# Opening two stages inside the ones before them, and fetching four tables' parts in one transfer

### What is the reference?

```python
x = x + 0.5 * moe0(ln(x))        # 32 experts, 4 of them per token, and a shared expert
x = x + attn0(ln(x))             # gated linear attention
x = x + 0.5 * moe0(ln(x))
x = x + 0.5 * ffn1(ln(x))        # 8 experts, 2 per token, computed densely
x = x + attn1(ln(x))             # below
x = x + 0.5 * ffn1(ln(x))

# attn1: every token is mixed with the one before it, and a decayed sum runs over the tokens
k = (x + xx * mix_k) @ Wk.T      # xx = previous token - x; 352 hidden features
r = (x + xx * mix_r) @ Wr.T
state = state * w + relu(k_t); out_t = state * r_t
out = layernorm(out @ Wv.T) * gamma + beta

# ffn1: scores = x @ router.T; the two best, softmax over them
h = silu(xb @ w1[e]) * (xb @ w3[e]); out += (h @ w2[e]) * score   # bf16
```

### What was edited?

`ffn1` and `attn1` get their first blocks' buffers, semaphores and operations from objects that outlive the stage (`DenseFirst`, `MixFirst`). With them, the attention's blocks 0 and 1 are normed inside rounds 7 to 9 of `ffn1a`, and block 0 (of 1) of `ffn1b` is normed, turned and scored inside rounds 6 and 7 of `attn1`. `attn1` starts with round 0, and both `warm` calls are gone. At the start of each of the three stages every engine but POOL waits for a memset that POOL issues once it has cleared the semaphores (`Opened`). `act_first` ends with the two groups of three exponentials, as they stood in `attn1`. `Combine` fetches the four tables' parts of a half block by one transfer of 1 MB, and block 0's parts of a table by one of 512 KB.

```diff
+class Opened:
+    def pool(self):
+        self.nc.gpsimd.memset(self.mark[:], 0.0).then_inc(self.sem, 1)
+    def wait(self, eng):
+        eng.wait_ge(self.sem, self.count)     # count rises by one before each of the three blocks
 # Combine
-        for half in range(2):
-            tiles = slice(half * (BT // 2), (half + 1) * (BT // 2))
-            self.nc.sync.dma_start(self.parts[:, half, n], tables(self.sums)[n][:, tiles]).then_inc(self.first_landed[n], 16)
+        rows = tables(self.sums)[n][:, 0:BT].rearrange("q (h t) d -> q h t d", h=2)
+        self.nc.sync.dma_start(self.parts[:, :, n], rows).then_inc(self.first_landed[n], 16)
...
-            for n in range(NTAB):
-                self.nc.sync.dma_start(self.parts[:, half, n], tables(self.sums)[n][:, tiles]).then_inc(self.landed[half], 16)
+            self.nc.sync.dma_start(self.parts[:, half], self.by_row[:, :, tiles]).then_inc(self.landed[half], 16)
 # ffn1, POOL
-                if not head:
-                    ln.pool_start()
-                each(pool, ln.pool, NB, 1 if head else 0)
+                opened.pool()
+                each(pool, ln.pool, NB, 1 if combine else 2)
+                if following:
+                    following.pool_first()
 # ffn1, DVE, in work(j2, j1, j0, je, jy); the dve_first call is the round's last
+                        if m == 2 and following and jy and not je:
+                            following.dve_mix_in(number(0))
+                    if following and j0 and not j1:
+                        following.dve_first()
 # ffn1, ACT, in work
+                        if m == 1 and following and je and not j0:
+                            following.act_normed(number(0))
+                        if m == 2 and following and je and not j0:
+                            following.ln.act(number(0))
...
+                    if following and je and not j0:
+                        following.act_first()
 # ffn1, PE, in work after up(je, 2) and spread(je, 1)
+                    if following and je and not j0:
+                        pe.wait_ge(xb_made, NB)
+                        following.ln.pe(number(0))
...
-                if not head:
-                    warm(nc, con, ps_t[:, 0, :], 3)
-                ln.pe(number(0))
-                score(number(0))
-                pe.wait_ge(ew.constants_cast, 1)
+                if combine:
+                    first.pe_turn(number(0))
+                    first.pe_score(number(0))
+                    pe.wait_ge(ew.constants_cast, 1)
                 staged(pe, work, NB)
+                if following:
+                    following.ln.pe(number(1))
+class MixFirst:
+    def dve_first(self):
+        v = self.nc.vector
+        self.ln.dve_moments(number(0), self.tile_of(number(0)))
+        v.wait_ge(self.mw.landed, 12 * 16)
+        v.tensor_scalar(self.rest[:], self.mw.mix[:], -1.0, 1.0, ALU.mult, ALU.add).then_inc(self.rest_made, 1)
+        v.memset(self.carry[:], 0.0).then_inc(self.carried, 1)
+        self.ln.dve_moments(number(1), self.tile_of(number(1)))
+    def act_first(self):
+        s.wait_ge(self.rest_made, 1)
+        self.act_mix_part(number(0))
+        self.act_normed(number(1))
+        self.ln.act(number(1))
+        s.wait_ge(self.mw.landed, 12 * 16)
...
 # attn1
+                    if jm and not jl:          # POOL
+                        dense.ln.pool_start()
+                        dense.ln.pool(number(0))
+                    if jk and not jm:
+                        dense.ln.pool(number(1))
+                    if jm and not jl:          # DVE, after the moments of jl
+                        dense.ln.dve_moments(number(0), lambda t: t)
+                    if jk and not jm:
+                        dense.ln.dve_moments(number(1), lambda t: BT + t)
+                    if jk and not jm:          # ACT, between keep_k(jk, 0) and keep_k(jk, 1)
+                        dense.act_apply(number(0), 0)
+                        dense.act_apply(number(0), 1)
+                    if jk and not jm:          # ACT, between keep_k(jk, 1) and keep_k(jk, 2)
+                        dense.act_turned(number(0))
+                    if jk and not jm:          # ACT, before y_normed(jy)
+                        dense.act_turned16(number(0))
+                    if jk and not jm:          # ACT, after y_normed(jy)
+                        dense.act_keep_raw(number(0))
+                        nc.scalar.preload_act_table_set(SILU)
+                    if jk and not jm:          # PE, between keys(jk, 1) and keys(jk, 2)
+                        pe.wait_ge(ln.xT_ready, NB)
+                        dense.pe_turn(number(0))
+                    if jk and not jm:          # PE, after keys(jk, 2)
+                        pe.wait_ge(k_kept, NMH * NB)
+                        dense.pe_score(number(0))
-                warm(nc, con, ps_t[:, 0, :], 3)
-                pe.wait_ge(weights, 12 * 16)
-                staged(pe, work, NB, start=-2)
+                pe.wait_ge(mw.landed, 12 * 16)
+                staged(pe, work, NB)
```

More of the change, by code:

```diff
@@ L1350, in dve @@
         rows = self.x[:, ds(b * BT + half * n, n), :]
-        v.wait_ge(self.landed[half], 16 * NTAB * b)
+        v.wait_ge(self.landed[half], 16 * b)
         v.tensor_tensor(parts[:, half, 0:2], parts[:, half, 0:2], parts[:, half, 2:4], ALU.add)\
@@ L2004, in _ @@
             def _(sp):
+                opened.wait(sp)
                 if combine:
@@ L2216, in _ @@
             def _(pe):
+                opened.wait(pe)
                 mm = nc.tensor.matmul
-                def score(j):
-                    b, p, i = j
-                    pe.wait_ge(ln.xT_ready, b + 1)
-                    after(pe, logits_kept, b)
-                    for k in range(KD):
-                        ins = mm(ps_r[0:E1, :], wr[:, k, :], ln.xT[:, p, k, :], start=k == 0, stop=k == KD - 1)
-                    ins.then_inc(raw_made, 1)
                 def turn_scores(j):
@@ L2270, in down @@
                     ins.then_inc(y_made, 1)
-                def turn(j):
-                    after(pe, xb_made, j[0])
-                    ln.pe(j)
                 def work(j2, j1, j0, je, jy):
@@ L2291, in work @@
                     if j1:
-                        turn(j1)
+                        first.pe_turn(j1)
+                    if following and je and not j0:
+                        pe.wait_ge(xb_made, NB)
+                        following.ln.pe(number(0))
                     if je:
@@ L2298, in work @@
                     if j1:
-                        score(j1)
+                        first.pe_score(j1)
                     if je:
@@ L2378, in attn1 @@
+def attn1(nc, name, x, con, mw, first, ps_k, dense, opened):
     with Scope(nc, name) as sc:
-        ps_t = sc.psum("ps_t", [P, KD, 512])
-        ps_k = sc.psum("ps_k", [P, 2, 512])
+        ps_t = first.ln.ps_t
         ps_r = sc.psum("ps_r", [P, 2, 512])
         ps_y = sc.psum("ps_y", [P, BT, D])
-        ln = NormShifted(sc, nc, x, con, BT, ps_t)
-        wk, wr, wv, mix, keep, gamma, beta, weights = (
-            mw.wk, mw.wr, mw.wv, mw.mix, mw.keep, mw.gamma, mw.beta, mw.landed)
-        rest = sc.sb("rest", [P, 2, KD])
@@ L2458, in work @@
                     if jl:
-                        norm(jl)
+                        first.pool_norm(jl)
                     if jk:
@@ L2463, in work @@
                         y_norm(jy)
[L2465 removed]
+                    if jm and not jl:
[3 more added lines that the diff above has]
+                        dense.ln.pool(number(1))
+                staged(pool, work, NB)
             @block.vector
             def _(dve):
+                opened.wait(dve)
                 v = nc.vector
[L2471 to L2478 removed]
                 def scan(j, m):
@@ L2535, in work @@
                     if jm:
-                        mix_in(jm)
+                        first.dve_mix_in(jm)
                     if jy:
@@ L2706, in macaron_kernel @@
         ew.place_constants(sc)
-        with Scope(nc, "mixing") as held:
-            mw = MixWeights(nc, held, w)
-            ffn1(nc, "ffn1a", x, con, ew, combine[1], load_next=mw.load, head=head)
-            attn1(nc, "attn1", x, con, mw)
-        ffn1(nc, "ffn1b", x, con, ew, x_out=x_out.rearrange("s (c q) d -> q (s c) d", q=P))
+        opened = Opened(nc, sc)
+        ps_t = sc.psum("ps_t", [P, KD, 512])
+        ps_k = sc.psum("ps_k", [P, 2, 512])
+        with Scope(nc, "dense1") as later:
+            dense = DenseFirst(nc, later, "first", x, con, ew, ps_t, ps_k[:, 0])
+            with Scope(nc, "mixing") as held:
+                mw = MixWeights(nc, held, w)
+                mixing = MixFirst(nc, held, "first", x, con, mw, ps_t)
+                with Scope(nc, "dense0") as also:
+                    dense0 = DenseFirst(nc, also, "first", x, con, ew, ps_t, ps_k[:, 0], ln=head)
+                    ffn1(nc, "ffn1a", x, con, ew, dense0, ps_k[:, 1], opened, combine[1], load_next=mw.load, following=mixing)
```

(2 more changed lines are left out.)

300 lines of the change are left out of this document (168 added, 132 removed).

### What does the profiler show before the change?

The page is one execution under the profiler, slowest core; times in us unless marked ns, Lnnn a source line. Parts: engine busy times, 40 slices in busy tenths (PEclk is TensorE's granted clock), DMA queues, the critical chain, the costliest instruction groups (busy, mean ns, idle before and its releaser), DMA issues. The chain is left out here.

```text
span 1143.0 us, 17155 instructions
## 1 busy us (share of the span) xinstructions
PE 1020.0 (89%) x5108; PEld 607.1 (53%) x5108; DVE 724.4 (63%) x2533; ACT 556.5 (49%) x1066; POOL 378.3 (33%) x448
## 2 busy tenths in 40 slices
PE   6999799969998899989998899867896999976997
PEld 4756566546664566656666566523333555642343
DVE  4588333157884476664797222378874899954885
ACT  6722233326665754549422333256664555425884
POOL 3006767800000233213017887311101355511110
PEclk9999899979999799989999999968888899997999
DMA  9849988854531702004429888664400000000012
GB/s 325 330 153 318 175 213 186 158 177 136 165 111 48 293 38 92 29 14 172 166 71 162 200 194 178 179 198 145 147 0 1 1 0 0 1 1 0 19 56 74
DMA packets 81126, 140.71 MB, mean 123 GB/s; under 512 B 17776, under 2 KB 48864, under 8 KB 78944
## 3 DMA queue, kind: packets, MB, share of 16 engines
q1 hardware_dynamic: 65696, 117.58, 29.7%
q0 software_dynamic: 15360, 22.29, 13.0%
HBM read 82.17 MB, written 58.72 MB: 123 GB/s over the span
## 5 line engine op out<-in xcount | busy, mean ns | idle before, releaser
L737 POOL DMA_INDIRECT ffn_sums<-ffn0a_xT,ffn0a_into x40 | 62.6, 1566 | 20.0 <-issue 8.7
L737 POOL DMA_INDIRECT ffn_sums<-ffn0b_xT,ffn0b_into x40 | 62.5, 1563 | 14.0 <-issue 8.9
L1769 POOL TENSOR_TENSOR attn_attend_state_m<-attn_attend_state,attn_attend_heads 128x512 f32<-128x512 f32 x15 | 19.1, 1272 | 87.4 <-DVE attn_attend_state L1811 81.8
L2627 PE MATMUL attn_ps_k<-attn_xk,mixing_wk 128*128 128x512 f32 (+1 forms) x96 | 46.7, 610 | 0.0
L1193 DVE TENSOR_TENSOR ffn0b_h<-ffn0b_sg,ffn0b_ps_b 128x160 f32<-128x160 f32 x32 | 10.3, 321 | 56.7 <-ACT ffn0b_sg L1028 56.6
L2632 PE MATMUL attn_ps_r<-attn_xr,mixing_wr 128*128 128x512 f32 (+1 forms) x96 | 45.2, 593 | 0.9 <-DVE attn_out L2496 0.9
L866 PE MATMUL ffn0b_ps_b<-ffn0b_early,main_x 128*128 128x160 f32 x256 | 42.2, 309 | 3.5 <-DMA main_x<-w_experts 3.1
L1193 DVE TENSOR_TENSOR ffn0a_h<-ffn0a_sg,ffn0a_ps_b 128x160 f32<-128x160 f32 x32 | 10.3, 321 | 54.9 <-ACT ffn0a_sg L1028 54.8
L888 PE MATMUL ffn0b_ps_b<-main_x,ffn0b_h 128*32 128x256 f32 (+2 forms) x144 | 44.2, 408 | 0.0
L2642 PE MATMUL attn_ps_y<-mixing_wv,attn_out 128*128 128x256 f32 (+1 forms) x192 | 43.0, 380 | 1.2 <-DVE attn_out L2496 1.2
L888 PE MATMUL ffn0a_ps_b<-main_x,ffn0a_h 128*32 128x256 f32 (+2 forms) x144 | 43.5, 403 | 0.0
(11 more groups left out here) (511 smaller groups left out, 2747.9 us busy)
## 6 DMA issues: line engine op xcount, KB each, us to landing
main_spare<-ffn_sums SPq DMA_DIRECT2D x128, 256.0 KB, 3.6
main_x<-w_experts SPq DMA_DIRECT2D x16, 1536.0 KB, 7.7
ffn_sums<-main_lent SPq DMA_DIRECT2D x36, 512.0 KB, 5.8
ffn_sums<-main_x SPq DMA_DIRECT2D x28, 512.0 KB, 4.1
ffn_rows<-ffn0a_early SPq DMA_DIRECT2D x8, 512.0 KB, 9.7
ffn_rows<-ffn0b_early SPq DMA_DIRECT2D x8, 512.0 KB, 2.8
x_out<-main_x SPq DMA_DIRECT2D x8, 512.0 KB, 2.9
main_x<-x_in SPq DMA_DIRECT2D x3, 1024.0 KB, 10.5
```

What stands on the lines that cost most here:

```text
L737: g.indirect_dma_start(out=sums[:, :], out_offset=IndirectOffsetOnAxis(ap=into[:, at, j:j + 1], axis=0), in_=ys[:, n % NY, :], in_offset=N ...
L1769: g.tensor_tensor(state_m[:], state[:], heads[:].unsqueeze(1).to_broadcast([P, 2, D]), ALU.mult).then_inc(s_masked, 1)
L2627: ins = mm(ps_k[0:rows, m % 2], wk[:, k, at:at + rows], xk[:, p, k, :], start=k == 0, stop=k == KD - 1)
```

### How fast was the old version?

| what | value |
|---|---|
| time, median of 3 runs | 1146.94 us (1146.87 to 1148.68) |
| profiled execution: time | 1146.33 us |
| profiled execution: span of its records | 1143.0 us |
| PE busy | 1020.0 us (89%) |
| DVE / ACT / POOL busy | 724.4 (63%) / 556.5 (49%) / 378.3 us (33%) |
| granted PE clock, mean of the execution | 0.937 of full speed |

### What was predicted before the run?

Time was taken to be lost where PE has no work, at two thin seams. 9.0 + 7.2 − 0.5 + 0.4 = 16.1 off 1146.33 gives 1130.2; the median lies 0.6 above, so 1131 us, range 1127 to 1137.5.

### Did it help?

Change in run time: -1.4%.

| | median, us | runs |
|---|---|---|
| kernel before, same chip | 1147.81 (1146.87 to 1149.11) | 4 |
| changed kernel | 1129.29 (1126.74 to 1132.54) | 4 |

The ratio is 0.9856, with a 95% interval of 0.9829 to 0.9883. The profiled execution took 1126.74 us with a span of 1123.8, against 1146.33 and 1143.0 before. The granted clock's mean is 0.944.

The account below looks back on a forecast made before the run.

Parts of the forecast that it names:

- likeliest case: Whole kernel: the forecast of 1131 us holds within 1128 to 1134; chance 0.65.
- Seam one: From `ffn1a`'s end to the attention's round 0: starts at 880.9 and not 889.9, 9.0 us gained, bounds 7.0 to 10.5.
- The insertion: End of `ffn1a`'s round 7: DVE's moments of two blocks cost about 3.7 us, so the product at 861.10 comes at 864.8.
- Seam two: From the attention's end to `ffn1b`'s round 0: 7.2 us gained, bounds 5.5 to 8.1.
- the 0.9 for slow transposes: `ffn1b`'s opening: after PE's idleness, block 1's transposes take 1.97 us at a slow clock and not 1.07.
- the delay inside the attention: End of the attention: dense pieces put before `down` make it, the chain behind it and the block's end 2.1 us late.
- The first dense stage's opening: Before PE's first transposes and DVE's first sum: the wait for POOL loses 0.5 us (0.2 to 1.0).
- The transfers: Joined transfers: 1 MB lands in 5.5 us, hidden; up to 0.8 of DVE's 0.83 wait comes back, 0.4 us gained.
- its other estimate: Landing of a 1 MB transfer: 4.4 us, from the Trainium skill's 2.0 us plus bytes at 436 GB/s.
- The clock rival, 1136: Both stages' openings: without `warm`, 5 us more of PE work each at 1.2 GHz, 2.5 us each; chance 0.10.
- Covered only in part, 1136: Both seams: inserted work makes each tail grow by 2.5 us more than forecast; chance 0.15.
- late landing, 1155: Both combines: 1 MB transfers take 14.4 us, DVE waits at L1352, some 24 us of waits; chance 0.03.

### Why was the prediction right, step by step?

The forecast was 1131.0 us, and the median is 1129.3, inside the likeliest case's 1128 to 1134. The terms, in the profiled pair (span 1143.0 to 1123.8, 19.2 less):

- **Seam one, 9.0 forecast, 10.2 measured** (S to K, 37.55 to 27.32; 11.4 against the trace with the transfers only). The chain is right in each member. The insertion put the product at 864.59 (864.8 forecast), and the exponentials ended at 879.1 (879.8), because the apply of block 1 began 0.3 sooner and the transposes took 1.04 where I took 1.5. From there to the first product it was 0.8 and not 1.1. A last 0.2 is a slip of the forecast: it sets its 880.9 against 889.9, but the first key product stood at 890.14.
- **Seam two, 7.2 forecast, 9.0 measured** (K to F 9.8 less, F to end 0.8 more). Undoing it cost 9.2 us in the medians. Where the one seam ends and the other begins depends on the clock at K: with the transfers only, the first four key passes took 2.56 and not 3.45, and K to F is 0.9 shorter for it. Both seams together are surer: S to F is 190.3 in the kernel before, 190.6 with the transfers only, and 170.3 in the changed kernel. The opening's end and the 0.9 for slow transposes are as forecast. The mis-sized term is the delay inside the attention: 2.1 forecast, 0.3 found. Pieces in front of `down` did cost 1.5 (keys of round 7 were 11.4 earlier than before, `down` 9.9), but 1.1 came back in round 6. There POOL's addition of beta ran beside a scan before (first fence, kernel before); with POOL's norm for `ffn1b` in front of it, it starts when the scan ends (second fence, changed kernel):

```profile
998.89 2.35 POOL L2442 TENSOR_TENSOR main_x<-main_x,mixing_beta 128x1024 f32<-128x1024 f32 x1
999.63 2.69 DVE L2486 TENSOR_TENSOR_SCAN attn_st<-mixing_keep,attn_carry,attn_kr 96x512 f32<-96x512 f32 x1 [1.35 <-ACT attn_kr L2587]
```

```profile
989.38 1.31 DVE L2592 TENSOR_TENSOR_SCAN attn_st<-mixing_keep,mixing_first_carry,attn_kr 96x512 f32<-96x512 f32 x1 [1.22 <-ACT attn_kr L2666]
...
990.66 2.35 POOL L2551 TENSOR_TENSOR main_x<-main_x,mixing_beta 128x1024 f32<-128x1024 f32 x1
```

The shift between the two traces is 10.2 at the scan's start and 11.6 at its end. The scan of round 6 took 2.7 us in all three traces whose attention has no dense pieces and 1.3 in all eleven with them. That this is what the attention gained is argued from the traces and not tried alone; in round 0 the same overlap was worth nothing.

- **The first dense stage's opening, 0.5 forecast, 0.6 measured.** From the end of POOL's last instruction in `ffn0b` to T it is 6.5 us in the two traces without `Opened` there and 7.1 with it. What the wait alone costs was not tried by leaving it out.
- **The transfers, 0.4 gained forecast, some 1.3 lost measured** before T (0.65 at each expert stage). This is the one step that failed in its sign. The forecast took the wait of 0.83 for a matter of issue time. But DVE adds a table when all of it has landed. A whole table's part in one transfer of 512 KB has a median landing of 4.6 us. The halves of 256 KB that took its place in the kernel with the first block in halves have one of 3.7 us in the first expert stage and 3.3 in the second. The joined 1 MB parts landed in 5.4 us (5.5 forecast; the 4.4 of its other estimate was 1.0 short), and no DVE instruction of blocks 1 to 7 waited for one. Whether they gain anything inside the dense stage stays open: S to K and T to S differ by as much between traces of one code.
- **The clock rival, 1136**: `ffn1b`'s opening paid 0.9 and no more. The first key products took 3.40 us for four passes, as before (3.45). The Trainium skill (*TensorE: Matmul & The Clock Gate*, Why this matters for your kernels) has an idle PE pay in its next burst. The trace agrees on the kind, and on the size it says that the removed `warm` calls had protected little of what is left in the opening; six or nine products put back ahead of the seam brought nothing.
- **Covered only in part, 1136**, and **late landing, 1155**, didn't happen.

The two seams come to 19.2. T was 1.6 later in this pair, and T to S, 1.6 shorter, gave it back; I take that piece for scatter, since T to S varies by more between traces of the same code there (105.8 to 107.9). By the terms the gain is 19.2 − 0.6 − 1.3 = 17.3, beside 18.5 and 17.8 in the medians and a forecast of 16.1.

### What carries over to other kernels?

At a seam between two stages, lay the next stage's first steps into the last rounds of the one before, and count the whole chain: here 18.8 us stayed of 29.0, because the moved work lengthens the tail. Then look at what stands behind each moved piece in its engine's queue: one block's 1.8 us of moments, moved into round 6, took 2.1 us off the seam. The other block's, moved ahead of the gates that TensorE waits for in round 7, made it 6.0 us longer (31.20 against 25.21). And where the user waits for all of a thing, joining its transfers may cost: here 0.65 us each time.

### What did the runs show of the hardware?

- **The granted clock falls at slightly different places in executions of the same instructions.** In the trace with nine warm products, whose code is the changed kernel's up to the attention's end, the transposes of the attention's block 0 took 1.94 behind an idle time of 0.58, and 1.06 in the changed kernel behind the same 0.58. Here they are:

```profile
866.78 0.37 PE L2299 MATMUL ffn1a_ps_c<-ffn1a_gate_t,main_pick 16*128 16x512 bf16 x1 [1.79 <-DVE ffn1a_h L2163]
867.73 1.94 PE L276 MATMUL main_ps_t<-main_con,mixing_ln_xn 128*128 128x128 f32 x8 [0.58 <-ACT mixing_ln_xn L2498]
```

  T to S varies from 105.5 to 108.1 us over the traces and F to end from 100.9 to 103.0 over those with both seams. An edit of 1 us in such a stage can be seen only in an interval that lies at one clock throughout.
- **The clock rises late after idleness, and not always equally late.** Behind 4.2 us of idle time the first four key passes took 3.4 to 3.8 us, and the four after them 1.9 or up to 3.1. Behind 2.05 us of idle time they took 3.78 once and 1.98 once.
- **VectorE takes longer beside a GpSimd addition on a large operand.** Beside POOL's 128x1024 addition a scan over 512 columns took 2.65 us (round 0, changed kernel) and 2.69 (round 6, kernel before) and not 1.28, and the mixing 2.31 and not 1.41. Moving the addition behind the scan moved the loss to the mixing.
